# First attention: divided rows turned by transposing DMAs out of SBUF, output bias added by GpSimd

### What does this kernel compute?

```python
B, N, D = 16, 256, 128      # x: (16, 256, 128) float32
H, DH = 16, 64

def _L0_attn_ref(x, Wq, Wk, Wv, Wo, bo):
    q, k, v = split_heads(x @ Wq), split_heads(x @ Wk), split_heads(x @ Wv)
    q, k = jax.nn.elu(q) + 1.0, jax.nn.elu(k) + 1.0
    z = jnp.einsum('bhnd,bhd->bhn', q, k.sum(axis=2))[..., None] + 1e-6
    kv = jnp.einsum('bhnd,bhne->bhde', k, v)
    out = jnp.einsum('bhnd,bhde->bhne', q, kv) / z
    out = out.transpose(0, 2, 1, 3).reshape(x.shape[0], x.shape[1], H * DH)
    return out @ Wo + bo

x = _layernorm(x + _L0_attn_ref(x, ...), axis=-1)
...
```

### Which lines change?

The two halves of the divided rows now lie side by side in one tile, `a_onhl`. For each tile of 128 rows SyncE issues one transposing DMA from `a_onhl` to `a_onT`, SBUF to SBUF: 128 partitions with 2048 float16 each, 512 KB. Both TensorE's transposes of these rows and ScalarE's copies out of PSUM are gone, and so are the identity in float16 and the row of 64s. The bias is loaded as 128 equal rows, and GpSimd adds it to the residual rows in `x_all` ahead of `add_residual`; the bias matmul is gone. SyncE's queue issues, for each batch b in this order, the load of x for b + 2 and the two turns of b. TensorE now waits for each tile's turn with a semaphore of its own.

```diff
--- before.py
+++ after.py
@@ -104,13 +104,10 @@
     den = c.sb("a_den", [P, MIX, 6])
     rden = c.sb("a_rden", [P, MIX, 6])
     on = c.sb("a_on", [P, 2, 3 * P])
-    onh = c.sb("a_onh", [P, 2, TT, HD], F16)
-    onl = c.sb("a_onl", [P, 2, TT, HD], F16)
-    onT = c.sb("a_onT", [P, TT, 2, 2, BANK], F16)
+    onhl = c.sb("a_onhl", [P, 2, TT, 2, HD], F16)
+    onT = c.sb("a_onT", [P, TT, 2, PAIRS, P], F16)
     woh = c.sb("a_woh", [P, PAIRS, D], F16)
     wol = c.sb("a_wol", [P, PAIRS, D], F16)
-    row64 = c.sb("a_row64", [1, P])
-    identh = c.sb("a_identh", [P, P], F16)
     rows = c.sb("a_rows", [P, TT, D])
     stats = c.sb("a_stats", [P, TT, 6])
     mv = c.sb("a_mv", [P, TT, 2])
@@ -121,7 +118,7 @@
     assert PIECES == B - 2 * PEELED
     ps_proj = [c.ps(f"a_ps_proj{j}", [P, BANK]) for j in range(RING)]
     ps_mix = [c.ps(f"a_ps_mix{j}", [P, BANK]) for j in range(2)]
-    ps_turn = [c.ps(f"a_ps_turn{j}", [P, BANK]) for j in range(2)]
+    ps_turn = c.ps("a_ps_turn", [P, BANK])
     ps_out = c.ps("a_ps_out", [P, TT, D])
 
     x_in_ready = [c.sem(f"a_x_in_ready{j}") for j in range(2)]
@@ -138,8 +135,8 @@
     feat_free = c.sem("a_feat_free")
     mix_ready = c.sem("a_mix_ready")
     mix_free = c.sem("a_mix_free")
-    on_turned = c.sem("a_on_turned")
-    onT_ready = c.sem("a_onT_ready")
+    onT_ready = [c.sem(f"a_onT_ready{t}") for t in range(TT)]
+    biased = c.sem("a_biased")
     onh_ready = c.sem("a_onh_ready")
     onl_ready = c.sem("a_onl_ready")
     out_ready = c.sem("a_out_ready")
@@ -174,25 +171,35 @@
                 sp.dma_start(w_full[j], a["L0_attn_W" + n]).then_inc(w_ready[j], 16)
             load(1, 1)
             sp.dma_start(wa["o"][:, :, :], a["L0_attn_Wo"].rearrange("(m p) n -> p m n", p=P)).then_inc(wa["ready"], 16)
-            sp.dma_start(wa["bo"][:, :], a["L0_attn_bo"].rearrange("(a n) -> a n", a=1)).then_inc(wa["ready"], 16)
+            sp.dma_start(wa["bo"][:, :], a["L0_attn_bo"].partition_broadcast(P)).then_inc(wa["ready"], 16)
             sp.dma_start(x_all[:, :, :], x_dram.rearrange("(t p) d -> p t d", p=P)).then_inc(x_all_ready, 16)
             for j, n in enumerate("qkv"):
                 sp.dma_start(qkv[:, j * D:(j + 1) * D], a["L0_ffn_W" + n].rearrange("p h f -> p (h f)"))\
                     .then_inc(qkv_ready, 16)
             load_small_weights(sp, a, w, wa)
-            with sp.Fori(0, B // 2 - 1) as i:
-                for p in range(2):
-                    sp.wait_ge(x_turned, 2 * i + p + 1)
-                    load(2 * i + p + 2, p)
+            def turn_on(b, p, t):
+
+                sp.wait_ge(onl_ready, (b * TT + t + 1) * len(APG))
+                if not zero(b):
+                    sp.wait_ge(out_ready, b)
+                sp.dma_start_transpose(onT[:, t, :, :, :].rearrange("p l m q -> p (l m) q"),
+                                       onhl[:, p, t, :, :].rearrange("p l n -> p (l n)")).then_inc(onT_ready[t], 16)
+
+            def batch(b, p, first, next1, next2):
+                if next2:
+                    sp.wait_ge(x_turned, b + 1)
+                    load(b + 2, p)
+                for t in range(TT):
+                    turn_on(b, p, t)
+
+            for b in range(B):
+                batch(b, b % 2, b == 0, b + 1 < B, b + 2 < B)
 
         @block.gpsimd
         def _(pool):
             nc.gpsimd.memset(kv[:, :, :], 0.0).then_inc(slots_set, 1)
             nc.gpsimd.memset(v[:, :, :, :, 0:1], 1.0).then_inc(slots_set, 1)
             nc.gpsimd.memset(v[:, :, :, :, VB - 1:VB], 1.0).then_inc(slots_set, 1)
-            nc.gpsimd.memset(row64[:, :], W_SCALE).then_inc(slots_set, 1)
-            pool.wait_ge(consts_ready, CONSTS)
-            nc.gpsimd.tensor_copy(identh[:, :], ident[:, :]).then_inc(slots_set, 1)
             def load(n):
                 pool.dma_start(*weight_piece(a, n, piece[:, n % 2, :])).then_inc(piece_ready[n % 2], 16)
 
@@ -204,14 +211,24 @@
 
                 t, m0, m1, u = rows_of(b, n)
                 pool.wait_ge(onh_ready, u + 1)
-                nc.gpsimd.tensor_tensor(onl[:, p, t, m0 * P:m1 * P], on[:, n % 2, 0:(m1 - m0) * P],
-                                        onh[:, p, t, m0 * P:m1 * P], ALU.subtract).then_inc(onl_ready, 1)
+                nc.gpsimd.tensor_tensor(onhl[:, p, t, 1, m0 * P:m1 * P], on[:, n % 2, 0:(m1 - m0) * P],
+                                        onhl[:, p, t, 0, m0 * P:m1 * P], ALU.subtract).then_inc(onl_ready, 1)
+
+            def add_bias(b):
+
+                if zero(b):
+                    pool.wait_ge(wa["ready"], W_A)
+                    pool.wait_ge(x_all_ready, 16)
+                rows = x_all[:, ds(b * TT, TT), :]
+                nc.gpsimd.tensor_tensor(rows, rows, wa["bo"][:, :].unsqueeze(1).broadcast_to([P, TT, D]), ALU.add)\
+                    .then_inc(biased, 1)
 
             load(0)
             load(1)
             def batch(b, p, first, next1, next2):
                 for n in range(len(KVG), MIX):
                     on_lo(b, p, n)
+                add_bias(b)
                 if not first:
                     power(b - 1)
 
@@ -228,12 +245,14 @@
         @block.tensor
         def _(pe):
             pe.wait_ge(consts_ready, CONSTS)
-            pe.wait_ge(slots_set, 5)
+            pe.wait_ge(slots_set, 3)
 
             def turn_x(b, p):
                 pe.wait_ge(x_in_ready[p], (b - p) * 8 + 16)
+                if not zero(b):
+                    pe.wait_ge(xTl_ready, b)
                 for t in range(TT):
-                    last = nc.tensor.transpose(ps_turn[0][:, t * P:(t + 1) * P], x_in[:, p, t, :], ident[:, :])
+                    last = nc.tensor.transpose(ps_turn[:, t * P:(t + 1) * P], x_in[:, p, t, :], ident[:, :])
                 last.then_inc(x_turned, 1)
 
             def halves(out, lhs_h, lhs_l, rhs_h, rhs_l):
@@ -288,28 +307,10 @@
                                             qT[:, p, m, t * P:(t + 1) * P], kv[:, m, :], start=True, stop=True)
                 last.then_inc(mix_ready, 1)
 
-            def turn_on(b, p, j):
-
-                t, half = divmod(j, 2)
-                if j == 0:
-                    pe.wait_ge(onl_ready, (b + 1) * TT * len(APG))
-                    pe.wait_ge(xTl_ready, min(b + 4, B) if isinstance(b, int) else b + 4)
-                elif j == 1:
-                    if not zero(b):
-                        pe.wait_ge(onT_ready, b * 4)
-                else:
-                    pe.wait_ge(onT_ready, b * 4 + j - 1)
-                bank = ps_turn[j % 2][:, :].bitcast(F16)
-                for l, src in enumerate((onh, onl)):
-                    for i in range(4):
-                        m = 4 * half + i
-                        last = nc.tensor.transpose(bank[:, l * BANK + i * P:l * BANK + (i + 1) * P],
-                                                   src[:, p, t, m * P:(m + 1) * P], identh[:, :])
-                last.then_inc(on_turned, 1)
-
             def out_part(b, j):
                 t, half = divmod(j, 2)
-                pe.wait_ge(onT_ready, b * 4 + j + 1)
+                if half == 0:
+                    pe.wait_ge(onT_ready[t], 16 * (b + 1))
                 if j == 0:
                     pe.wait_ge(w["split_small"], 1)
                     pe.wait_ge(wa["ready"], W_A)
@@ -317,21 +318,17 @@
                         pe.wait_ge(out_used, b)
                 out = ps_out[:, t, :]
                 for i in range(4):
-                    m, at = 4 * half + i, slice(i * P, (i + 1) * P)
-                    nc.tensor.matmul(out, onT[:, t, half, 0, at], woh[:, m, :], start=(m == 0), stop=False)
-                    nc.tensor.matmul(out, onT[:, t, half, 0, at], wol[:, m, :], start=False, stop=False)
-                    nc.tensor.matmul(out, onT[:, t, half, 1, at], woh[:, m, :], start=False, stop=False)
-                if half == 1:
-                    last = nc.tensor.matmul(out, row64[:, :], wa["bo"][:, :], start=False, stop=True)
-                    if t == TT - 1:
-                        last.then_inc(out_ready, 1)
+                    m = 4 * half + i
+                    nc.tensor.matmul(out, onT[:, t, 0, m, :], woh[:, m, :], start=(m == 0), stop=False)
+                    nc.tensor.matmul(out, onT[:, t, 0, m, :], wol[:, m, :], start=False, stop=False)
+                    last = nc.tensor.matmul(out, onT[:, t, 1, m, :], woh[:, m, :], start=False, stop=(m == PAIRS - 1))
+                if half == 1 and t == TT - 1:
+                    last.then_inc(out_ready, 1)
 
             def batch(b, p, first, next1, next2):
                 for m in range(PROJ):
                     if next1:
                         project(b + 1, 1 - p, m)
-                    if not first and 5 <= m < 9:
-                        turn_on(b - 1, 1 - p, m - 5)
                     if 1 <= m <= len(KVG):
                         key_values(b, p, m - 1)
                     elif 1 <= m <= MIX:
@@ -339,8 +336,6 @@
                     if not first and 6 <= m < 10:
```

(32 more changed lines are left out.)

### What did one profiled run look like?

One profiled execution on the slowest core, in us unless ns is written; L12 is line 12 of the kernel. 1 busy time (PEld: TensorE's weight loads), 2 busy tenths in 40 slices (PEclk: granted clock), 3 DMA queues, 4 the chain that ended last, 5 costly groups with the idle time before them and its releaser, 6 DMA issues. The chain is left out here.

```text
span 1630.3 us, 41595 instructions
## 1 busy us (share of the span) xinstructions
PE 1314.9 (81%) x14139; PEld 936.2 (57%) x14139; DVE 1125.8 (69%) x2916; ACT 949.0 (58%) x1922; POOL 740.8 (45%) x988
## 2 busy tenths in 40 slices
PE   6999999986888888751989820489899899899697
PEld 4788888873444444341666510267676676676566
DVE  4777777763666666561445855399989989989654
ACT  5878888863566565420222200388888888888442
POOL 1233332232344444467604767156555655655412
PEclk9999999995999999855999965799999999999889
DMA  6011001002000000001423311000000000000011
GB/s 183 8 33 32 20 28 32 13 1 112 29 11 6 6 6 3 1 14 56 107 57 83 82 39 29 7 5 9 5 3 6 3 3 6 3 0 1 2 52 39
DMA packets 55522, 46.42 MB, mean 28 GB/s; under 512 B 26372, under 2 KB 47494, under 8 KB 55432
## 3 DMA queue, kind: packets, MB, share of 16 engines
q1 hardware_dynamic: 47400, 23.31, 5.1%
q0 software_dynamic: 6464, 16.79, 3.5%
q10 hardware_dynamic: 1568, 5.11, 0.8%
HBM read 18.32 MB, written 16.52 MB: 21 GB/s over the span
## 5 line engine op out<-in xcount | busy, mean ns | idle before, releaser
L207 POOL TENSOR_TENSOR a_onl<-a_on,a_onh 128x384 f16<-128x384 f32 (+1 forms) x96 | 80.7, 841 | 259.0 <-ACT a_onh L405 257.6
L1787 POOL TENSOR_TENSOR c_ogl<-c_og,c_ogh 128x256 f16<-128x256 f32 x128 | 89.6, 700 | 187.9 <-ACT c_ogh L2010 187.9
L2072 DVE SCALAR_TENSOR_TENSOR c_sc<-c_ps_sc,c_sc 128x384 f16<-128x384 f32 x256 | 130.0, 548 | 28.9 <-ACT c_sc L1995 28.5
L1797 POOL TENSOR_SCALAR_AFFINE_SELECT c_sc<-c_sc 128x1024 f16<-128x1024 f16 x128 | 149.8, 1171 | 0.0
L931 ACT ACTIVATE b_probs<-b_ps_st 128x384 f32<-128x384 f32 x256 | 112.1, 493 | 57.7 <-PE b_ps_st L816 54.1
L1469 ACT ACTIVATE m_hh<-m_ps_h 128x512 f16<-128x512 f32 x78 | 46.6, 597 | 167.0 <-PE m_ps_h L1380 165.8
L1995 ACT ACTIVATE c_sc<-c_ps_sc 128x384 f16<-128x384 f32 x256 | 113.0, 502 | 39.5 <-PE c_ps_sc L1877 39.2
L991 DVE TENSOR_REDUCE b_negmax<-b_ps_sc 128x4 f16<-128x512 f32 (+1 forms) x128 | 116.7, 957 | 10.6 <-PE b_ps_sc L795 10.6
L1597 DVE SCALAR_TENSOR_TENSOR m_hl<-m_ps_h,m_hh 128x512 f16<-128x512 f32 x78 | 53.7, 688 | 95.9 <-ACT m_hh L1469 95.9
L1875 PE MATMUL c_ps_sc<-c_qT,c_kT 64*128 64x256 f32 x512 | 91.3, 429 | 23.2 <-DVE c_sc L2072 21.4
L1892 PE MATMUL c_ps_att<-c_vh,c_sc 128*128 128x65 f16 x1536 | 91.7, 194 | 22.7 <-POOL c_sc L1797 19.9
(11 more groups left out here) (327 smaller groups left out, 4725.1 us busy)
## 6 DMA issues: line engine op xcount, KB each, us to landing
moe_rows<-b_zeros ACTq DMA_DIRECT2D x2, 2496.0 KB, 11.4
moe_out<-m_eo SPq DMA_DIRECT2D x78, 64.0 KB
a_piece<-in_L_ffn_W_dram POOLq DMA_DIRECT2D x8, 512.0 KB, 4.8
a_x_in<-in_L_attn_x_dram SPq DMA_DIRECT2D x16, 128.0 KB, 2.1
out_dram<-d_final POOLq DMA_DIRECT2D x8, 256.0 KB, 2.7
b_x_in<-x_all SPq DMA_DIRECT2D x14, 128.0 KB, 2.0
c_x_in<-x_all SPq DMA_DIRECT2D x14, 128.0 KB, 2.0
a_piece<-in_L_attn_w_qkv_dram POOLq DMA_DIRECT2D x3, 512.0 KB, 3.8
```

Source lines behind the costliest of these rows:

```text
L207: nc.gpsimd.tensor_tensor(onl[:, p, t, m0 * P:m1 * P], on[:, n % 2, 0:(m1 - m0) * P], onh[:, p, t, m0 * P:m1 * P], ALU.subtract).then_inc( ...
L1787: nc.gpsimd.tensor_tensor(ogl[:, p, :, at], og[:, m % 2, :, :], ogh[:, p, :, at], ALU.subtract)\
L1797: nc.gpsimd.affine_select(out=diag, in_=diag, compare_op=ALU.is_ge, fill=0.0, base=0, pattern=[[0, 4], [0, 2], [1, P]], channel_multiplier ...
L2072: nc.vector.scalar_tensor_tensor(sc[:, (h // 2) % 2, 1, h % 2, :], ps_sc[h % 2][:, 0:SC], SCALE, sc[:, (h // 2) % 2, 0, h % 2, :], ALU.mul ...
```

### How fast was the old version?

| | |
|---|---|
| median of 3 runs | 1630.61 us (1628.94 to 1632.36) |
| profiled execution, own time | 1631.99 us |
| span of the profile | 1630.3 us |
| busy in the span: PE / PEld | 1314.9 us (81%) / 936.2 us (57%) |
| busy in the span: DVE / ACT / POOL | 1125.8 us (69%) / 949.0 us (58%) / 740.8 us (45%) |
| stage of the first attention | about the first 380 us; a batch takes about 21.6 us |
| 100 to 300 us, all in that stage | PE busy 98%, DVE 77%, ACT 82%, POOL 30%, granted clock 1.00 |

### Faster or slower?

Run time went up by 0.89%.

| | before | after |
|---|---|---|
| median of the runs | 1630.39 us (4 runs) | 1644.99 us (4 runs, 1644.35 to 1649.05) |
| ratio of the times, 95% interval | | 1.0089, [1.0072, 1.0105] |
| span of the profile | 1630.3 us | 1647.4 us |
| one batch of the first attention (distance between turns of x, mean of the last nine) | 21.6 us | 23.6 us |
| last row of the stage (`x_all`) starts at | 378.5 us | 391.5 us |

The kernel became 0.9% slower, where 0.7% faster was forecast. The medians lie 14.6 us apart. In the two profiled executions, whose spans lie 17.1 us apart, the stage of the change ends 13 us later.

What follows compares the result with a forecast made beforehand. The prediction took TensorE to bound the first attention and summed 1631 - 67 (removed work) + 45 (wait for x) + 4 (stage end) + 6 (clock) = 1619 us, range 1570 to 1680 us; chances 0.52 faster, 0.08 within 0.2%, 0.40 slower.

Steps and rivals of the forecast that it cites:

- What bounds the stage: First attention: TensorE bounds it, busy 21.27 us of a 21.6 us batch at the full granted clock.
- The gain of the removed transposes and bias matmul: TensorE in the first attention: turns and bias matmul removed, 4.2 us a batch, about 67 us over sixteen batches.
- VectorE still fits: First attention: VectorE's 16.61 us of work a batch still fits into the 17.4 us left.
- GpSimd's sum is off the path: First attention: GpSimd's sum with the bias costs nothing, as GpSimd is busy for 6.29 us of the batch.
- The new wait for x: TensorE's turn of x: the load behind the second turn comes late, about 3.5 us in thirteen batches, 45 us.
- The turn was put at 4.75 us of queue time: SyncE's queue: the 512 KB transposing DMA holds it 4.75 us, estimated from 1.19 us for 128 KB.
- The rival price, 8 us of queue time: SyncE's queue: turns hold it 8 us each, TensorE waits about 9 us a batch, kernel about 1695 us; no separate chance.
- The load behind the turn was put at its old 2.1 us to landing: SyncE's load of x behind the second turn: lands 2.1 us after its issue, at 250.2 us.
- The clock, allowed 6 us: TensorE in the first attention: 6 us allowed for a clock that falls in the new gaps.
- The end of the stage, 4 us: End of the first attention: some 4 us added, as the last turn is no longer hidden.
- In the batches themselves it never waited for them: First attention: rows of `a_onT` come in time, with about half a batch between turn and use.

### Why was the prediction wrong?

The forecast was 1619 us; 1644.99 us were measured, 0.9% slower than before. The main cause of the loss is that the load of the x that TensorE turns next comes too late, since it stands on SyncE's queue behind the second transposing DMA of the batch: TensorE idles 3.4 us in most batches for it, and then works for some microseconds at about half its clock. With the load of x issued a batch earlier, ahead of the two turns, and nothing else changed, the kernel took 1596.05 us against 1631.46 us before. The same work is then a gain of 2.1%; in ratios, the place of that one issue is worth 1.0089 - 0.9793 = 3.0%, or 48 us. That is 3 us less than the 51 us that the forecast had for wait and clock together. What turned the forecast gain into a loss is the removed work: it was worth 35 us instead of 67 us.

- **What bounds the stage: right.** TensorE was busy for 98% of the time at full clock before the change. With the load out of the way each batch went from 21.6 us to 19.5 us.
- **The gain of the removed transposes and bias matmul, 4.2 us a batch or 67 us: this step failed.** It measured 2.1 us a batch and 35 us in all, for two reasons. First, the 4.2 us are a sum of the groups' busy time, and such a time counts the end of each group, which overlaps the work behind it. In the timeline of the kernel before, two groups of four transposes are busy for 0.39 us each, but the next work starts 0.44 us after the first of them:

```profile
251.40 0.39 PE L306 MATMUL a_ps_turn<-a_identh,a_onh 128*128 128x128 f16 x4
251.62 0.39 PE L306 MATMUL a_ps_turn<-a_identh,a_onl 128*128 128x128 f16 x4
251.84 0.89 PE L287 MATMUL a_ps_mix<-a_kv,a_qT 128*128 128x130 f32 x6
```

  That is 1.8 us a batch instead of 3.2 us. With the load of x early, TensorE's busy time in a batch, counted without overlaps, fell from 21.27 us to 93.3% of 19.5 us, 18.2 us: by 3.1 us and not by 4.2 us. Second, 1.0 us of these 3.1 us became idle time, as the next step says. The bias matmul's part, 1.0 us a batch, brought nothing when it was taken away alone: 1634.95 us against 1631.46 us.
- **VectorE still fits, with 16.61 us of work in 17.4 us: wrong.** With the load of x early, VectorE was busy for only 85% of the stage, and still TensorE waited 1.3 us in each batch for its copies of the key-value rows. A busy time that fits into the batch does not say that each result is there in time.
- **GpSimd's sum is off the path, since GpSimd is busy for 6.29 us of a batch: this was wrong, though it did not decide the result.** Busy time says nothing on what an operation does to its neighbours. In the kernel with the bias part alone, the sum ran beside a VectorE step that then took 0.69 us instead of 0.17 us, and GpSimd's power behind it came later; TensorE waited 1.2 us a batch. Moved to an idle place of GpSimd, the bias part gave 1629.26 us against 1633.52 us. In the whole change, moving it gave 1646.03 us, no gain: the wait for x hides it. On such neighbours the Trainium skill says, in SBUF — State Buffer, section "Who interferes with whom", that a `tensor_scalar` of VectorE can run in a mode that needs the port pair shared with GpSimd, and that whoever comes second is blocked for the whole instruction. The trace agrees: the step lasted 0.69 us beside a sum of 0.72 us, and 0.17 us away from it.
- **The new wait for x, 3.5 us in thirteen batches, 45 us: right in place, and near in size by luck.** There were twelve such waits, 36.2 us in all. The turn was put at 4.75 us of queue time, scaled from a smaller transposing DMA; it took 1.82 us. The rival price, 8 us of queue time, was further off. The load behind the turn was put at its old 2.1 us to landing; the median was 5.3 us. With 1.82 and 2.1 us x would have been there about when TensorE asked for it. Two things delay the load instead. The turn's 512 KB are still moving when it is issued. In one batch of the kernel after, the turn was issued at 186.30 us, the load of x at 188.13 us, and the turn's bytes had moved by about 190.2 us. In the two of the twelve batches in which no other load runs beside it, x came 2.8 and 2.9 us after its issue and TensorE waited 1.86 and 1.00 us. In the ten others GpSimd's queue loads a weight piece of 512 KB at the same moment: the load took 4.8 to 5.9 us and the wait was 3.3 us on average. So about 2 us of a wait of 3.3 us go with the piece, which the forecast did not look at. This is read from batches of one kernel; no run moved the piece. In the Trainium skill, DMA: Bandwidth & Descriptors, section "Queues, rings and completion order", each DMA engine takes the descriptors of a ring in order. The trace agrees: up to 190.2 us little more than the turn's 512 KB moved, and x moved behind them. With the load on ScalarE's queue it landed after 2.2 us, but there it was issued ahead of both the second turn and the piece, so the run does not separate queue order from a sharing of the DMA engines.
- **The clock, allowed 6 us: too low.** After 3.8 us of idling TensorE was granted 0.50 for 2 us and 0.70 for the next 2 us, a loss of about 1.6 us, and the like in ten other batches. With 16 useless matmuls in each wait the granted clock stayed at 1.00 and the kernel took 1633.41 us, ratio 1.0013 in place of 1.0089: the clock cost at least 12 us, and the bare wait the rest.
- **The end of the stage, 4 us: close.** TensorE waits once, 5.5 us, for the last turned rows. In the batches themselves it never waited for them, as forecast.

By ratios to the kernel before, the removed work with the load in time gives a gain of 2.1%; the wait for x takes 1.0013 - 0.9793 = 2.2%, and the clock 0.8%; together +0.9%. (They add up because each is a difference of the same ratios.) The forecast had the gain at 4.1%, the wait at 2.8% and the clock at 0.4%. The 2.2% are about 36 us, as much as the twelve waits; but the parts are not cleanly apart, as the wait for x also hides a part of the wait for VectorE's copies (9.0 us over the stage, against 18.5 us with the load early), and the useless matmuls lasted in three batches longer than the wait, by some 7 us in all.

What stays open: whether the load would land in time on another queue while a turn is in flight; how much of the wait would go if the weight piece alone were issued at another moment; and how much the 35 us would grow if VectorE's chain at the end of a batch were shorter.

### What carries over to other kernels?

Before new DMAs go onto an in-order queue, look at what already stands on it, and at what other queues load at that moment: a small prefetch behind a large transfer that waits for the end of a batch becomes as late as that transfer, and later still beside another large load. Moving the prefetch ahead was worth 3.0% here. Size removed matmuls by the distance between starts in the timeline, not by a group's busy time. Before TensorE's batch is made shorter, ask for each result that it takes from another engine when it comes, and not only how busy that engine is. An idle gap on TensorE cost more than its length here, as the clock fell behind it; a run that only fills the gap with useless matmuls shows the two parts apart.

### What did the runs show of the hardware that was not expected?

- A transposing DMA out of SBUF of 512 KB (128 partitions of 2048 float16) held its queue for 1.82 us and landed 4.3 us after its issue; one from HBM of 128 KB held it for 1.19 us. The queue time did not grow in proportion to the bytes.
- A load of 128 KB issued right behind such a DMA on the same queue came after 2.8 and 2.9 us, and after 4.8 to 5.9 us where another queue had just begun a load of 512 KB; on a free queue it landed after 2.1 us.
- A gap of 3.8 us on TensorE was followed by a granted clock of 0.50 and 0.70 in the next two windows of 2 us. All eleven waits of 1.86 to 3.80 us were followed by such a fall; a wait of 1.00 us was not. Sixteen matmuls without use in the gap made the kernel 0.76% faster than the gap alone.
- A VectorE `tensor_scalar` on 128 x 2 numbers took 0.69 us instead of 0.17 us beside a GpSimd sum of 128 x 256.
